# Four places in place of two for the raw weight items of the second cross attention

## What was changed

There are four places, the buffers `e_raw0` to `e_raw3`, at 66, 68.5, 180 and 203 KB. The first two stand where the two places stood. 203 KB is where the self attention's `dr_hi` and `dr_lo` stand, from which transfers stack the queries, so SP now also waits for the last of these transfers (`d_stack`). The next load into a place waits until the item four before it is split. The places' semaphores are two of before and two used again from the first feed-forward part. SP's `f_tab` load waits for the last item.

```diff
-        e_raw = at("e_raw", 66, [2, ITEM], F32)
+        e_raw = [at(f"e_raw{i}", (66, 68.5, 180, 203)[i], [ITEM], F32) for i in range(4)]
-        e_in = [sem(f"e_in{i}") for i in range(2)]
+        e_in = [Again(sem("e_in0"), 0), Again(sem("e_in1"), 0), Again(c_up, STEPS), Again(c_gate, STEPS)]
...
-            for j in range(2):
-                sp.dma_start(e_raw[:, j, :], io["we"][j]).then_inc(e_in[j], 16)
-            with sp.Fori(1, 24) as i:
-                for j in range(2):
-                    sp.wait_ge(e_wlo, 2 * i + j - 1)
-                    sp.dma_start(e_raw[:, j, :], io["we"][2 * i + j, :, :]).then_inc(e_in[j], 16)
+            for i in range(2):
+                sp.wait_ge(d_stack[i], stacked(B - 1, 2 + i))
+            for j in range(4):
+                sp.dma_start(e_raw[j][:, :], io["we"][j]).then_inc(e_in[j].sem, 16)
+            with sp.Fori(1, 12) as i:
+                for j in range(4):
+                    sp.wait_ge(e_wlo, 4 * i + j - 3)
+                    sp.dma_start(e_raw[j][:, :], io["we"][4 * i + j, :, :]).then_inc(e_in[j].sem, 16)
...
-            act.wait_ge(e_in[q % 2], 16 * (2 * group + q // 2 + 1))
+            act.wait_ge(e_in[q].sem, e_in[q].past(16 * (group + 1)))
             act.nop(nofuse=True)
-            nc.scalar.mul(ew_hi[:, group % 2, q, :], e_raw[:, q % 2, :], WS).then_inc(e_whi, 1)
+            nc.scalar.mul(ew_hi[:, group % 2, q, :], e_raw[q][:, :], WS).then_inc(e_whi, 1)
...
-            nc.vector.scalar_tensor_tensor(out=ew_lo[:, group % 2, q, :], in0=e_raw[:, q % 2, :], scalar=WS,
+            nc.vector.scalar_tensor_tensor(out=ew_lo[:, group % 2, q, :], in0=e_raw[q][:, :], scalar=WS,
...
-        y_second = [Again(e_in[0], 16 * 24), Again(e_in[1], 16 * 24), Again(d_stack[0], 12 * 16 * 2 * B), Again(d_stack[1], 12 * 16 * 2 * B)]
+        y_second = [Again(e_in[0].sem, 16 * 12), Again(e_in[1].sem, 16 * 12), Again(d_stack[0], 12 * 16 * 2 * B), Again(d_stack[1], 12 * 16 * 2 * B)]
...
+            sp.wait_ge(e_wlo, 4 * 12)
             sp.dma_start(f_tab[:, :], io["f_tab"]).then_inc(f_tab_in.sem, 16)
```

## The program it belongs to

```python
q_hk = (hidden_q @ Wq.T).reshape(Bv, Sv, H, K)              # H 16, K 128
q_big = jnp.einsum('bshk,hkq->bshq', q_hk, w_kc_q)          # q 384
q_big = _apply_rope(q_big, sin_q[None, :, None, :], cos_q[None, :, None, :])
kv_r = _apply_rope(kv_c, sin_k[None], cos_k[None])
q_r = jnp.einsum('bshq,hqr->bhsr', q_big, W_qr)
k_r = jnp.einsum('bld,hdr->bhlr', kv_r, W_kr)
scores = jnp.einsum('bhsr,bhlr->bhsl', q_r, k_r)
attn = jax.nn.softmax(scores, axis=-1)
ctx_c = jnp.einsum('bhsl,bld->bhsd', attn, kv_r)
ctx_lat = jnp.einsum('bhsd,hkd->bhsk', ctx_c, w_kc_kv)
return ctx_lat.transpose(0, 2, 1, 3).reshape(Bv, Sv, H * K) @ Wo.T
```

## The kernel as it stood

| | before |
|---|---|
| median of 3 runs | 2230.38 us (2227.3 to 2234.76) |
| profiled execution | 2235.34 us |
| its span | 2233.5 us |
| busy: PE, DVE, ACT, POOL | 84%, 66%, 35%, 27% |
| this cross attention, the first item split to the last of the 16 products | about 1253 to 1792 us |
| items' transfers | 48 of 320 KB, median 2.9 us from issue to landing |

### Profiler output for the unedited kernel

One profiled execution on the slowest core, in us unless ns is written; L12 is line 12 of the kernel. 1 busy time (PEld: TensorE's weight loads), 2 busy tenths in 40 slices (PEclk: granted clock), 3 DMA queues, 4 the chain that ended last, 5 costly groups with the idle time before them and its releaser, 6 DMA issues.

```text
span 2233.5 us, 31800 instructions
## 1 busy us (share of the span) xinstructions
PE 1875.6 (84%) x10980; PEld 938.7 (42%) x10980; DVE 1468.7 (66%) x2349; ACT 774.9 (35%) x1187; POOL 611.9 (27%) x419
## 2 busy tenths in 40 slices
PE   7998676669899997899997699999999588569970
PEld 3443343334344443455554344444444244335540
DVE  5558776768774434566664699999999644453328
ACT  3333345443223232544543322222222321423431
POOL 3200000018993013222320033333333000224433
PEclk9999888879999998999999899999999799669995
DMA  7322011122440000000001100000000202423324
GB/s 275 114 75 81 1 38 63 60 76 99 175 171 29 1 1 16 20 17 22 19 19 52 30 24 18 23 23 23 18 23 23 69 29 94 166 72 108 116 98 184
DMA packets 51589, 143.28 MB, mean 64 GB/s; under 512 B 8031, under 2 KB 15071, under 8 KB 47264
## 3 DMA queue, kind: packets, MB, share of 16 engines
q1 hardware_dynamic: 45248, 123.28, 16.0%
q0 software_dynamic: 6240, 18.62, 2.6%
HBM read 106.22 MB, written 31.20 MB: 62 GB/s over the span
## 4 chain that ended last, share of the span: by engine, by line
PE 48%; issue 24%; DVE 15%; POOL 6%; ACT 4%; DMA 2%; DVEq 0%; POOLq 0%; SPq 0%; ACTq 0%
PE banks L119 9%; PE banks L121 8%; PE banks L120 8%; POOL e_p L1743 6%; PE banks L951 4%; PE banks L949 4%; PE banks L1399 3%; PE banks L961 2%; PE banks L963 2%; DVE resid L151 1%; DVE bn_raw L140 1%; DVE ch_lo L1039 1%; PE banks L1365 1%; PE banks L1294 1%; DVE d_nmax L1545 1%
## 5 line engine op out<-in xcount | busy, mean ns | idle before, releaser
L1743 POOL TENSOR_TENSOR e_p<-e_p,e_t 128x512 f32<-128x512 f32 x128 | 161.5, 1273 | 364.3 <-DVE e_t L1991 363.7
L949 PE MATMUL banks<-xT_hi,wc 128*128 128x512 f16 x512 | 194.3, 379 | 2.9 <-DVE c_hid L1034 1.9
L951 PE MATMUL banks<-xT_lo,wc 128*128 128x512 f16 x512 | 194.2, 379 | 0.0
L1983 DVE TENSOR_TENSOR e_p<-banks,e_cos 128x512 f32<-128x512 f32 x192 | 131.2, 683 | 15.7 <-PE banks L121 15.7
L1991 DVE TENSOR_TENSOR e_t<-banks,e_sin 128x512 f32<-128x512 f32 x192 | 131.1, 683 | 0.0
L1545 DVE TENSOR_REDUCE d_nmax<-banks 128x1 f32<-128x384 f32 (+1 forms) x192 | 87.9, 503 | 45.6 <-PE banks L1367 45.4
L505 POOL TENSOR_SCALAR raw<-raw 128x2048 f32<-128x2048 f32 (+2 forms) x8 | 28.8, 3604 | 318.7 <-DMA raw<-wd 281.0
L1039 DVE TENSOR_TENSOR ch_lo<-c_hid,ch_hi 128x512 f16<-128x512 f32 x64 | 84.0, 1312 | 43.8 <-ACT ch_hi L1005 43.8
L1034 DVE SCALAR_TENSOR_TENSOR c_hid<-banks,tern,c_silu 128x512 f32<-128x512 f32 x64 | 47.8, 746 | 97.2 <-PE banks L951 93.7
L1491 ACT ACTIVATE d_prob<-banks 128x512 f32<-128x512 f32 x160 | 92.8, 598 | 34.4 <-PE banks L1381 31.2
L961 PE MATMUL banks<-wc,ch_hi 128*128 128x512 f16 x256 | 97.2, 380 | 5.8 <-DVE ch_lo L1039 3.5
(11 more groups left out here) (381 smaller groups left out, 4984.3 us busy)
## 6 DMA issues: line engine op xcount, KB each, us to landing
raw<-wc SPq DMA_DIRECT2D x24, 1024.0 KB, 4.8
e_raw<-we SPq DMA_DIRECT2D x48, 320.0 KB, 2.9
p_raw<-wf SPq DMA_DIRECT2D x16, 768.0 KB, 5.6
wsplit<-p_cut SPq DMA_DIRECT2D x16, 768.0 KB, 4.0
f_w<-wsplit SPq DMA_DIRECT2D x16, 768.0 KB, 6.3
f_back<-ybuf SPq DMA_DIRECT2D x8, 1024.0 KB, 13.2
xT_raw<-xT SPq DMA_DIRECT2D x4, 1024.0 KB, 16.5
wa_raw<-wa SPq DMA_DIRECT2D x4, 1024.0 KB, 10.5
```

The lines of the kernel that those rows point to most:

```text
L949: nc.tensor.matmul(banks[:, w, :], wc[:, KC * w + k, bass.ts(e, P)], xT_hi[:, k, bass.ts(b, S)], start=k == 0, stop=False)
L951: last = nc.tensor.matmul(banks[:, w, :], wc[:, KC * w + k, bass.ts(e, P)], xT_lo[:, k, bass.ts(b, S)], start=False, stop=k == KC - 1)
L1743: nc.gpsimd.tensor_tensor(e_p[:, a, c, :], e_p[:, a, c, :], e_t2[:, c, :], ALU.add)\
L1983: nc.vector.tensor_tensor(e_p[:, a, c, :], banks[:, c, :], e_cos[:, c, :], ALU.mult).then_inc(e_rot, 1)
```

## Timing with the edit

New time over old: 0.9904, so faster.

| | before | with four places |
|---|---|---|
| median | 2231.97 us (2227.3 to 2234.76, 4 runs) | 2212.49 us (2207.81 to 2213.07, 4 runs) |
| ratio to before | | 0.9904, 95% interval 0.9887 to 0.9921 |
| profiled execution, its span | 2235.34, 2233.5 us | 2211.93, 2210.1 us |
| first split to the stage's first matmul | 9.31 us | 5.45 us |
| from there to the first split of the products | 495.37 us | 494.07 us |

The ratio with its interval is an estimate from all the runs and not the quotient of the two medians, which is 0.9913 and lies within the interval. The same holds for the ratios further down.

The account below looks back on a forecast made before the run. Item loads were taken to hold the kernel up only at the stage's start and in the products, where VectorE would then set the pace. Gains of 3.2 + 11.3 = 14.5 us gave 2216 us, range 2209 to 2223.

Parts of the forecast that it names:

- The start gains 3.2 us: Stage's start: four items split in one go, 1255.1 to 1258.2; TensorE starts near 1259.2 instead of 1262.4, 3.2 us gained.
- The new wait for the stacking transfers: Ahead of the stage's first loads: claimed to cost nothing, as those transfers stand ahead of the issues in the same queue.
- Nothing changes inside the pairs of heads: Between start and products: one item comes per unit and nobody waits, so no gain expected there.
- Two groups of the products: Products: loads run under evictions, VectorE sets the pace; two groups of 10.5 us become 5.6, 9.8 us gained.
- The first period: First period of the products, which had one round of load and split less: gives about 2.5 us.
- 1 us is taken off: Deduction from the products' gain, 1 us, for transfers that overlap and land later.
- a higher clock: Products: a TensorE that idles less may keep its clock up, for 1 to 3 us more.
- The stage behind moves up whole: Stage behind the products: moves up whole, since its loads are released by this stage's steps.
- nothing was given back: Counter-case: next part, held by expert-weight transfers or lower clock, gives back all the gain; 2 us more for transfers, 2232 us.

## Afterwards

### Why the prediction was right, and which of its terms was too small

The prediction said 2216 us, 14.5 us below before, with a range of 2209 to 2223. Measured were 2212.49 us, 19.5 below a median before that had itself moved from 2230.38 to 2231.97. The main cause is as forecast: with two places the splitting of the weight items waited for their loads, and with four the load of an item lies under the work on the four before it. In the two traces 14.9 of 20.1 us come from the products (the 16 products of `w_kc_kv x Wo`, in four groups of four), where a group no longer goes through two rounds of load and split, and 3.9 us from the stage's start. With the loads released as before, in the same four buffers, the products went back from 20.7 to 34.2 us; with only the third and fourth item loaded late as before, and all later loads early, the products kept 20.5 us and the kernel took 2216.5 us against 2233.3.

Point by point:

- *The start gains 3.2 us, as four items can be there in time.* It gained 3.86 (9.31 to 5.45 us from the first split to the first matmul). The prediction left 1.0 us between the end of VectorE's fourth split and the first matmul; it took 0.44. The new wait for the stacking transfers cost nothing that shows: the items were issued at 1178.6 us and used from 1251.9.
- *Nothing changes inside the pairs of heads.* Nearly so. The units keep their pace: the first eviction of a query (`eq_hi`) starts at 1267.23 and the last at 1730.85 before, at 1262.38 and 1726.03 after, 463.6 us both times. But 1.3 us were gained at the end of the stretch, which the prediction did not have. They lie in the last twelve matmuls of the scores, which took 5.39 us before and 4.13 after:

```profile
1744.63 5.39 PE L1793 MATMUL banks<-e_p,e_g 128*64 128x512 f32 x12 [4.42 <-POOL e_p L1743]
```

```profile
1739.81 4.13 PE L1795 MATMUL banks<-e_p,e_g 128*64 128x512 f32 x12 [4.43 <-POOL e_p L1745]
```

- *Two groups of the products go from 10.5 to 5.6 us each, set by VectorE.* They went from 20.84 to 11.23 us, a gain of 9.6 where 9.8 were forecast. This was the largest term and it held. With four places and the transfers of the products left out the stretch was only 0.7 us shorter, and VectorE was busy for 97% of it.
- *The first period gives 2.5 us.* It gave 2.8. It now ends with TensorE's twelve matmuls at the low clock, 0.51 by the granted clock.
- *The last group has no term in the sum, and 1 us is taken off for transfers that overlap and land later.* Here the sum was mis-sized. The last group went from 6.81 to 4.34 us, as its matmuls took 0.38 us in place of 0.63: it now runs at the full granted clock, 1.00 against 0.63. The prediction named a higher clock as worth 1 to 3 us but left it out of the sum. It measured 2.5 us. The transfers did land later (in the products a median of 3.6 us after the issue, where it was 3.1), and leaving them out gave 0.7 us. But the first three groups gained 12.4 us with them, as much as the terms held before the deduction (12.3), so the deduction made the sum 1 us too small.
- *The stage behind moves up whole.* It does, and nothing was given back: from the first matmul behind the products to the end of the span it is 440.2 us before and 438.0 after.

With 2.5 us for the last group, 1.3 for the scores, 0.7 more at the start and 1.1 for the first three groups without the deduction, the forecast of 14.5 becomes the 20.1 of the traces. Against the medians' 19.5 it was 5 us too small.

Was it the clock rather than the loads? With two places and TensorE kept busy between the groups by idle matmuls, every matmul of groups two to four ran at full clock, and the products still took 32.1 of 35.6 us; the kernel's ratio was 0.9994 (0.9979 to 1.0008). So the loads carried most of the gain. The last group's 2.5 us are the clock's, and with four places they came without any change to TensorE's work: its idle time before that group fell from 5.25 us to 1.95. The Trainium skill, "TensorE: Matmul & The Clock Gate", section "HAM oscillation", describes a TensorE that waits for transfers between bursts and starts each burst at the low clock. The trace before agrees: groups two, three and four each began with matmuls of about 0.6 us behind idle time of 3.5 to 5.3 us, and loads fill 44% of the chain of waits there.

Left open: why the last scores ran faster. They took 5.39 us in the traces of all three kernels that load the third and fourth item late, and 4.10 to 4.16 in those of all three that load them early, though the work and the idle time of 4.4 us before them were the same. That is one trace for each kernel, and what in the earlier start could do this was not tried. How much of the products' gain four places would bring with the clock held low wasn't tried either.

### What to carry to other kernels

Look for the stretch in which a pipeline's pace changes. Here two places were enough for 495 us in which one item came per unit, and cost 15 us in 36 us in which four came at once. The load of one item takes 2.9 us and its two splits 1.6, so with two places the splitting waits. With as many places as items in a burst, four, the loads cost 0.7 us at most; three were not tried. And when a wait is taken from ahead of TensorE, put the clock into the sum: look at the granted clock of each stretch and price the matmuls that are left on the path at both levels.

### What the runs showed of the hardware

- With more transfers of 320 KB in flight each landed somewhat later: in the products the median from issue to landing rose from 3.1 us (2.8 to 3.8) to 3.6 (2.7 to 4.1), and one of 4.1 us stood on the chain of waits after. Between the start and the products, where one item is loaded at a time, it was 2.9 us in both traces. The Trainium skill, "DMA: Bandwidth & Descriptors", section "Anatomy of one DMA — SWDGE (gpsimd) path", splits a transfer into about 2.0 us that does not depend on its size and a part that does; by its fit for the GpSimd path an item would take an estimated 2.75 us. The items here are issued by SP and take 2.9, close to it; no run here shows the two parts apart.
- The clock fell in a group that followed only 2.5 us of idle time: in the third group of the products after, the first six matmuls took 0.38 to 0.41 us each and the other six 0.62 and 0.63, with a mean granted clock of 0.72. The fourth, behind 2.0 us of idle time, ran at full clock throughout.
- The same twelve matmuls of the scores behind the same 4.4 us of idle time ran with a mean granted clock of 0.50 in the trace before and 0.67 in the trace after. In all six traces the faster ones go with the earlier start, some 480 us ahead.
